# Two-layer graph kernel: layer 0 keeps its attention matrix unnormalised and scales in PSUM, takes one exponential, and forms several products in plain f32

### Which function is being tuned?

```python
# layer 0
Xw = X @ Wv + bv
sj = Xw @ aw[:d, 0]; si = Xw @ aw[d:, 0]
e = leaky_relu(sj[:, None, :] + si[:, :, None] + ab[0], negative_slope=0.2)
alpha = A * exp(e)
transition = alpha / (sum(alpha, axis=-1, keepdims=True) + 1e-12)
H = 0; Xk = X
for k in range(3):
    H = H + Xk @ Wk[k] + bk[k]
    Xk = transition @ Xk
x = layernorm(X + relu(H))
# layer 1
query = x @ Wq_w.T + Wq_b; keyt = x @ Wk_w.T + Wk_b; value = x @ Wv_w.T + Wv_b
weight = adj * exp(query @ keyt.T)
weight = weight / sum(weight, axis=2, keepdims=True)
out = layernorm(x + weight @ value)
```

### What does the change do?

- Layer 0: alpha stays unnormalised. `az` multiplies it with z, which has a column of ones, so that the row sum comes as column 256 of the product. The inverse scales the product in place in PSUM (`scale_u`, on ScalarE or VectorE), and x W1 is added to it by later matmuls that accumulate; for h `scale_h` on VectorE scales and adds the bias, and x W0 is accumulated after it. So the x part now comes after the T part. The row-sum matmuls, the transposes that spread the inverse, `t_all` and the split of T are gone, as is the bias matmul of each graph.
- Leaky ReLU is one ScalarE function (Prelu), followed by one exponential over the pair, and `s_columns` is on ScalarE.
- In plain f32, with no hi and lo parts: z of graphs 0 and 1, M, all of the products weights times values, and G, scores and values of the last pair.
- The key bias of layer 1 enters as a bias of the exponential. The epsilon of the layer norms goes into the statistics instead of an addition. The buffers in SBUF are no longer rings.
- `columns` and the biases are loaded from ScalarE's queue, the other loads are reordered, and so are the lists of all engines.

```diff
@@ constants
-WARM_UP = 6
-Z_COLS = D + 4
+Z_COLS = D + 2
+PLAIN_Z = 2
@@ sync: order of the loads
-wv0t, cols, w2, xt(0) by graph, w1, adjt(0), xt(1), wq1, wk1, w0, bias, x(0), v, bv, adjt(1), x(1), xt/adjt/x(2), xt/adjt/x(3)
+wv0t, w2, xt(0) by graph, xt(1), adjt(2), wq1, wk1, adjt(0), w1, w0, x(1), xt(2), adjt(1), xt(3), adjt(3), x(3), x(0), x(2), v
+            act.dma_start(cols[:], columns).then_inc(ld_cols, 16)
@@ scalar
-                for g in range(PG):
-                    nc.scalar.activation(e_full[:, r, g], spread_of(p)[:, g], ACT.Exp, bias=s_cols[:, r, g, 0:1])
-                    last = nc.scalar.activation(e_slope[:, r, g], spread_of(p)[:, g], ACT.Exp,
-                                                bias=s_cols[:, r, g, 2:3], scale=SLOPE)
+                    last = nc.scalar.activation(e_all[:, g], spread_of(p)[:, i], ACT.Prelu, bias=s_cols[:, g, 0:1],
+                                                alpha=SLOPE)
+            def exp_(p):
+                nc.scalar.activation(e_all[:, pair], e_all[:, pair], ACT.Exp).then_inc(e_set[p], 1)
+            def scale_u(g):
+                act.wait_ge(row_inv_set, g + 1)
+                nc.scalar.activation(u_of(g), u_of(g), ACT.Copy, scale=row_inv[:, g:g + 1]).then_inc(u_scaled[g], 1)
@@ vector
-                nc.vector.tensor_tensor(e_max[:, r], e_full[:, r], e_slope[:, r], ALU.max).then_inc(e_max_set, 1)
-                nc.vector.tensor_tensor(t_all[:, r], alpha[:, r], spread_of(p), ALU.mult).then_inc(t_set, 1)
+            def row_sum_(g):
+                dve.wait_ge(az_mm, g + 1)
+                nc.vector.tensor_scalar(row_sum[:, g:g + 1], layer0_of(g)[:, D:D + 1], ROW_EPS, None,
+                                        ALU.add).then_inc(row_sum_set, 1)
+            def scale_h(g):
+                dve.wait_ge(au_mm, g + 1)
+                nc.vector.scalar_tensor_tensor(out=h_of(g), in0=h_of(g), scalar=row_inv[:, g:g + 1], in1=bias_all[:, 0],
+                                               op0=ALU.mult, op1=ALU.add).then_inc(h_scaled, 1)
@@ tensor
-            def row_sum_(p): ...
-            def spread_inv(p): ...
-            def u_x(g): split_product(u_of(g), xt_of(g), weights(D, 2 * D), True, False)
-            def u(g): split_product(u_of(g), [(t_hi[:, r, i], t_lo[:, r, i])], [(z_hi[:, r, i], z_lo[:, r, i])], False, True)
+            def plain_product(to, stationary, moving):
+                for n, (s, m) in enumerate(zip(stationary, moving)):
+                    last = mm(to, s, m, start=n == 0, stop=n == len(stationary) - 1, skip_group_check=True)
+                return last
+            def az(g):
+                pe.wait_ge(z_lo_set, g + 1)
+                if g % PG == 0:
+                    pe.wait_ge(a_lo_set[g // PG], 1)
+                split_product(layer0_of(g)[:, 0:V_COLS], [(a_hi[:, g], a_lo[:, g])], [(zv_hi[:, g], zv_lo[:, g])],
+                              True).then_inc(az_mm, 1)
+            def u_x(g):
+                pe.wait_ge(u_scaled[g], 1)
+                split_product(u_of(g), xt_of(g), [(w1_hi[:, c], w1_lo[:, c]) for c in range(C)], False).then_inc(u_mm, 1)
+            def au(g):
+                pe.wait_ge(u_lo_set, g + 1)
+                split_product(h_of(g), [(a_hi[:, g], a_lo[:, g])], [(u_hi[:, g], u_lo[:, g])], True).then_inc(au_mm, 1)
+            def h_x(g):
+                pe.wait_ge(h_scaled, g + 1)
+                split_product(h_of(g), xt_of(g), [(w0_hi[:, c], w0_lo[:, c]) for c in range(C)], False).then_inc(h_mm, 1)
@@ tensor: z of graphs 0 and 1, and the output product of layer 1
+                if g < PLAIN_Z:
+                    last = plain_product(layer0_of(g)[:, 0:Z_COLS], [xt_in[:, p, i, c] for c in range(C)],
+                                         [wz_raw[:, c] for c in range(C)])
-                split_product(vo_of(g)[:, 0:V_COLS], [(wt_hi[:, r, i], wt_lo[:, r, i])],
-                              [(v_hi[:, r, i], v_lo[:, r, i])], True, True).then_inc(o_mm, 1)
+                last = plain_product(o_of(g)[:, 0:V_COLS], [alpha[:, g]], [v_plain[:, g]])
@@ tensor: the list of steps
-            score_weights(); score_bias(); z_(0); z_(1); u_x(0); spread_s(0); u_x(1); z_(2); z_(3)
-            row_sum_(0); spread_s(1); spread_inv(0); m_products(); u(0); u(1); u_x(2); row_sum_(1); h_x(0)
-            h(0); spread_inv(1); h_x(1); h(1); u_x(3); u(2); u(3); z_(4); z_(5); h_x(2); spread_s(2)
...
-            values(6); last_g(0); last_g(1); values(7); o(4); o(5); scores(6); scores(7); den_mm(6)
-            den_mm(7); o(6); o(7)
+            warm_up(8); score_weights(); score_bias(); z_(0); z_(1); bias_products(); spread_s(0); z_(2); z_(3)
+            m_products(); az(0); spread_s(1); az(1); u_x(0); u_x(1); az(2); au(0); az(3); au(1); h_x(0); h_x(1)
+            u_x(2); u_x(3); z_(4); au(2); z_(5); x1_transposes(0); au(3); spread_s(2); h_x(2); h_x(3); g_(0); z_(6)
...
+            g_(2); au(7); o(2); o(3); h_x(7); vs(4); last_transposes(6); vs(5); last_g(6); o(4); values(6)
+            last_transposes(7); o(5); scores(6); last_g(7); values(7); scores(7); den_mm(6); o(6); den_mm(7); o(7)
```

More of the change, by code:

```diff
@@ L92, in two_layer_graph_kernel @@
         xt_in = sb("xt_in", [128, PAIRS, PG, C, N])
-        x_in = sb("x_in", [128, PAIRS, PG, D])
-        adjt_in = sb("adjt_in", [128, PAIRS, PG, N])
+        x_in = sb("x_in", [128, GRAPHS, D])
+        adjt_in = sb("adjt_in", [128, GRAPHS, N])
         xt_hi, xt_lo = (sb(n, [128, PAIRS, PG, C, N], F32R) for n in ("xt_hi", "xt_lo"))
[L98 to L101, removed]
@@ L120, in two_layer_graph_kernel @@
[L120 to L125, removed]
+        s_cols = sb("s_cols", [128, GRAPHS, 2])
+        zv_hi, zv_lo = (sb(n, [128, GRAPHS, V_COLS], F32R) for n in ("zv_hi", "zv_lo"))
@@ new lines, in two_layer_graph_kernel @@
+        e_all, alpha = (sb(n, [128, GRAPHS, N]) for n in ("e_all", "alpha"))
+        a_hi, a_lo = (sb(n, [128, GRAPHS, N], F32R) for n in ("a_hi", "a_lo"))
+        row_sum, row_inv = (sb(n, [128, GRAPHS]) for n in ("row_sum", "row_inv"))
+        u_hi, u_lo = (sb(n, [128, GRAPHS, D], F32R) for n in ("u_hi", "u_lo"))
+        y_all = sb("y_all", [128, GRAPHS, D])
+        stats1, stats2 = (sb(n, [128, GRAPHS, 9]) for n in ("stats1", "stats2"))
+        mean_var1, mean_var2 = (sb(n, [128, GRAPHS, 2]) for n in ("mean_var1", "mean_var2"))
@@ L129, in two_layer_graph_kernel @@
+        k_bias, e_c, den, den_inv, o_scale = (
+            sb(n, [128, GRAPHS]) for n in ("k_bias", "e_c", "den", "den_inv", "o_scale"))
         layer0 = psum("layer0", [128, LAYER0_BANKS, BANK])
@@ L235, in two_layer_graph_kernel @@
+        last_x1t_set, last_g_set = (
+            {g: sem(f"{n}{g}") for g in range(LAST, GRAPHS)} for n in ("last_x1t_set", "last_g_set"))
+        w_set, v_plain_set, y_out_set = (
+            [sem(f"{n}{g}") for g in range(GRAPHS)] for n in ("w_set", "v_plain_set", "y_out_set"))
         block = ctx.enter_context(nc.Block())
@@ new lines, in s_columns, with leaky @@
+            def s_columns(g):
+                act.wait_ge(z_mm, g + 1)
+                if g == 0:
+                    act.wait_ge(s_const_set, 3)
+                nc.scalar.activation(s_cols[:, g], layer0_of(g)[:, D:Z_COLS], ACT.Identity,
+                                     bias=s_half[:]).then_inc(s_cols_set, 1)
+            def high_z(g):
+                act.wait_ge(z_mm, g + 1)
+                nc.scalar.copy(zv_hi[:, g, 0:D], z_of(g)).then_inc(z_hi_set, 1)
+            def leaky(p):
+                act.wait_ge(s_spread_mm, p + 1)
+                for i in range(PG):
+                    g = PG * p + i
+                    last = nc.scalar.activation(e_all[:, g], spread_of(p)[:, i], ACT.Prelu, bias=s_cols[:, g, 0:1],
+                                                alpha=SLOPE)
+                last.then_inc(leaky_set, 1)
@@ new lines, in exp_, with high_a @@
+            def exp_(p):
+                pair = slice(PG * p, PG * p + PG)
+                act.wait_ge(leaky_set, p + 1)
+                nc.scalar.activation(e_all[:, pair], e_all[:, pair], ACT.Exp).then_inc(e_set[p], 1)
+            def high_a(p):
+                pair = slice(PG * p, PG * p + PG)
+                act.wait_ge(alpha_set[p], 1)
+                nc.scalar.copy(a_hi[:, pair], alpha[:, pair]).then_inc(a_hi_set, 1)
+            def scale_u(g):
+                act.wait_ge(row_inv_set, g + 1)
+                nc.scalar.activation(u_of(g), u_of(g), ACT.Copy, scale=row_inv[:, g:g + 1]).then_inc(u_scaled[g], 1)
@@ new lines, in alpha_, with low_a @@
+            def alpha_(p):
+                pair = slice(PG * p, PG * p + PG)
+                dve.wait_ge(e_set[p], 1)
+                dve.wait_ge(adjt_loaded[p], 16)
+                nc.vector.tensor_tensor(alpha[:, pair], adjt_in[:, pair], e_all[:, pair],
+                                        ALU.mult).then_inc(alpha_set[p], 1)
+            def low_a(p):
+                pair = slice(PG * p, PG * p + PG)
```

(103 more changed lines are left out.)

901 lines of the change are left out of this document (329 added, 572 removed).

### What did one profiled run look like?

How to read it: one execution, slowest core, us unless ns; L and a number is a source line. 1 busy time by engine, 2 the same in 40 slices (tenths; PEclk the granted TensorE clock), 3 DMA queues, 4 the chain that set the end, 5 groups by cost and what they waited for, 6 DMA issues and landing times.

```text
span 70.7 us, 1381 instructions; the slowest of 8 cores (69.2 to 70.7 us)
## 1 busy us (share of the span) xinstructions
PE 60.8 (86%) x426; PEld 55.5 (79%) x426; DVE 51.0 (72%) x197; ACT 35.4 (50%) x102; POOL 29.5 (42%) x51
## 2 busy tenths in 40 slices
PE   4959399999999998999999999999999999968000
PEld 1249198988999996999989899999998999946000
DVE  1001716576999799199879599897999899997950
ACT  5103718677366263474286870473079838751300
POOL 4004414226400437972030693300595749657150
PEclk9999999999999999999999999999999999995555
DMA  0899899999710000000000000000002100022044
GB/s 0 137 223 235 245 288 351 287 296 234 284 57 12 0 5 0 0 0 0 0 14 0 0 0 0 0 0 0 0 0 101 57 0 5 0 79 74 0 158 139
DMA packets 4651, 5.79 MB, mean 82 GB/s; under 512 B 609, under 2 KB 3108, under 8 KB 4644
## 3 DMA queue, kind: packets, MB, share of 16 engines
q1 hardware_dynamic: 4644, 5.71, 28.3%
HBM read 4.66 MB, written 1.05 MB: 81 GB/s over the span
## 4 chain that ended last, share of the span: by engine, by line
PE 59%; DVE 18%; DMA 5%; issue 4%; POOL 4%; ACT 3%; POOLq 1%; SPq 1%; DVEq 0%; ACTq 0%
PE layer L872 30%; PE vo_banks L872 9%; PE xg_bank L872 6%; DMA cols<-in_columns 5%; PE sp_bank L901 3%; DVE y L806 3%; PE xg_bank L1012 2%; POOL x_bv L350 2%; POOL rstd L370 2%; DVE x L738 2%; PE sp_bank L953 2%; DVE stats L813 1%; PE sp_bank L968 1%; PE layer L991 1%; PE sp_bank L960 1%
## 5 line engine op out<-in xcount | busy, mean ns | idle before, releaser
L872 PE MATMUL layer<-w_hi,xt_hi 128*128 128x256 f32 (+1 forms) x48 | 15.4, 322 | 1.2 <-DVE w_lo L573 1.1
L872 PE MATMUL layer<-w_lo,xt_hi 128*128 128x256 f32 (+1 forms) x48 | 14.2, 296 | 0.0
L872 PE MATMUL layer<-w_hi,xt_lo 128*128 128x256 f32 (+1 forms) x48 | 14.2, 295 | 0.0
L872 PEld LDWEIGHTS layer<-w_hi,xt_hi 128*128 128x128 f32 x48 | 9.9, 206 | 1.8 <-issue 1.7
L872 PEld LDWEIGHTS layer<-w_lo,xt_hi 128*128 128x128 f32 x48 | 9.9, 206 | 0.0
L872 PEld LDWEIGHTS layer<-w_hi,xt_lo 128*128 128x128 f32 x48 | 9.8, 203 | 0.0
L350 POOL TENSOR_TENSOR x_bv<-x,bv_all 128x256 f32<-128x256 f32 x8 | 5.7, 731 | 9.0 <-DVE y L806 4.9
L466 ACT ACTIVATE gv_hi<-xg_bank,u_col 128x256 fp32r<-128x256 f32 x6 | 2.5, 473 | 7.5 <-PE xg_bank L872 7.5
L339 POOL TENSOR_TENSOR rstd<-var_eps,minus_half 128x2 f32<-128x2 f32 x4 | 2.8, 705 | 6.0 <-DVE var_eps L721 6.0
L370 POOL TENSOR_TENSOR rstd<-var_eps,minus_half 128x1 f32<-128x1 f32 x8 | 4.5, 570 | 1.9 <-DVE var_eps L823 1.8
L452 ACT CAST u_hi<-layer 128x256 fp32r<-128x256 f32 x8 | 3.0, 375 | 4.1 <-PE layer L872 4.1
(11 more groups left out here) (190 smaller groups left out, 200.8 us busy)
## 6 DMA issues: line engine op xcount, KB each, us to landing
wk_raw<-in_Wk SPq DMA_DIRECT2D x4, 256.0 KB, 6.1
x_in<-in_x SPq DMA_DIRECT2D x4, 256.0 KB, 8.7
out<-y_out SPq DMA_DIRECT2D x8, 128.0 KB, 1.7
xt_in<-in_xt SPq DMA_DIRECT2D x3, 256.0 KB, 8.8
adjt_in<-in_adjt SPq DMA_DIRECT2D x4, 128.0 KB, 8.4
wv0t_raw<-in_Wv0t SPq DMA_DIRECT2D x1, 256.0 KB, 3.5
xt_in<-in_xt SPq DMA_DIRECT2D x2, 128.0 KB, 4.5
wq_raw<-in_Wq SPq DMA_DIRECT2D x1, 256.0 KB, 6.6
```

The costliest lines, as they stand in the source:

```text
L872: last = mm(to, s, m, start=start and n == 0, stop=stop and n == len(terms) - 1, skip_group_check=True)
```

### What were the times without the change?

| | us |
|---|---|
| time, median of 3 runs (72.24 to 73.22) | 72.89 |
| span of the profiled execution (slowest core; cores 69.2 to 70.7) | 70.7 |
| PE busy (426 matmuls) | 60.8 (86%) |
| DVE busy (197 instructions) | 51.0 (72%) |
| ACT busy (102) | 35.4 (50%) |
| POOL busy (51) | 29.5 (42%) |
| 5.79 MB of DMA, nearly all of it in the first 20 us | |

### Did it help?

New time over old: 0.9416, so faster.

The changed kernel is faster: its time is 0.9416 of that of the kernel before (95% interval 0.9285 to 0.9546), which on 72.89 us is 68.6 us. In some executions, the profiled one of the changed kernel among them (cores 0 and 1), two cores ran at a lower granted clock and took some 4 us longer; such runs are left out of the ratio, and two undisturbed runs took 67.96 and 68.94 us.

A forecast was written before the change was run, and what follows sets the result against it. The prediction took TensorE to bound the kernel from about 17 to 55 us. From 72.9 us it took 2.0 at the start, 1.5 in the middle and 1.7 at the end: 67.7 us, between 64.5 and 71.5 us.

The forecast's parts named there:

- TensorE as the limit: Whole kernel: TensorE bounds it from about 17 to 55 us, the chain of waits lying on it almost without a break.
- The start: Opening: z of graphs 0 and 1 begins 1.7 us earlier and runs 0.8 us faster; part goes back, 2.0 us counted.
- The price of plain z: Opening, z of graphs 0 and 1: four f32 matmuls of 258 columns take about 2.1 us, against 2.94 us for twelve split.
- The middle: Layer 0 on TensorE: 2.5 us of matmuls and transposes gone, 1.0 us lost to new waits, net 1.5 us gained.
- The row-sum term: Middle, TensorE: eight row-sum matmuls, four pieces in 0.34 us, are gone, as part of the 2.5 us removed.
- Plain f32 products: Middle, TensorE: a plain product at 0.24 us for 256 columns beats three split ones at 0.35 us; nothing counted.
- the forecast's second case: Plain f32 products on TensorE: if one costs twice 0.24 us, it is a little dearer than three split ones at 0.35 us.
- The end: Last pair's chain: low parts of weights, values, x1 transposed and G leave it, 1.7 us gained.
- The slower side: TensorE waits some 1.5 us in each of four pairs, f32 takes four passes: 75 us; slower by over 2%: chance 0.10.

### Why was the prediction right, and where its terms were off?

The forecast was 67.7 us (64.5 to 71.5), from 72.9 us less 2.0 at the start, 1.5 in the middle and 1.7 at the end; measured was 0.9416 of before, 68.6 us. The direction and the main cause stand as forecast: TensorE works down one fixed list, which now begins its dense part earlier and has fewer matmuls. With the 32 matmul instructions that the change takes from layer 0 put back, the undisturbed cores took 67.6 instead of 65.2 us: 2.4 us of the 4.5 us by which core 4, undisturbed in both traces, became shorter. With z (x times W2, the first product of layer 0) of graphs 0 and 1 formed from hi and lo parts again, the one core of the profile that kept its clock took 66.8 us, 1.6 us more. But that the sum came so near is in part luck: counted for the same work on core 4, the start gave 0.8 us, the middle 4.4 us, and the end lost 0.7 us, an estimate from the timelines. Two terms were too large and one too small, and they cancel.

- **TensorE as the limit (17 to 55 us, almost without a break).** The chain that ended last has one break of 4 us in it: from 24.2 to 28.3 us it lies on VectorE, which then forms y, its statistics, low parts and x1 of the first pair.

```profile
24.21 0.43 DVE y L705
...
27.04 1.19 DVE x L738 x2
```

- **The start (2.0 us forecast).** The step was that z need not wait for casts and low parts, 1.7 us, and runs 0.8 us faster, less a part that goes back. On core 4 z begins at 6.44 instead of 7.88 us, as soon as its input has landed, and ends 1.5 us earlier. The faster z holds only for cores on which its twelve split matmuls went at 0.22 us (2.94 us on core 5, the core that was read); on core 4, where they went at 0.12 us, z took about 2.2 us before and 2.1 us after. New products for the biases, which the forecast didn't count, then take 1.25 us of TensorE's list, and so the first spread of the scores is 1.6 us earlier, with one step of 0.8 us (x W1 of graph 0) moved behind it. The price of plain z was right by two errors that cancel: eight f32 instructions of 128 columns in 2.08 us were taken for eight products, but are four, and on core 5 they ran at half the rate (1.16 us on core 4); z's eight instructions, at the full rate, took 2.1 us. What of the earlier start is due to the new order of the loads was not tried.
- **The middle (1.5 us forecast, 4.4 us for the same work).** The step was that 2.5 us of bias matmuls, row-sum matmuls and transposes leave a full TensorE, and 1.0 us is lost to waits for the scalings. The matmuls are worth 2.4 us by the run above. The waits were overrated: TensorE waits 0.4 us, once, for a scaling in PSUM, and waits of 1.0 us that it had before (0.6 us for a low part of z, 0.4 us for the score columns) are gone there. The row-sum term was low, too: the count took eight instructions where the trace has sixteen, 3.5 us in all instead of 2.5 us at 0.11 us each. The rest of the 4.4 us was not separated.
- **Plain f32 products (counted as nothing).** A product of 257 columns takes 0.46 us against 0.35 us for three fp32r matmuls, so it is dearer for TensorE, as the forecast's second case had it. What it gives is latency. With the last product of layer 1 split again, TensorE's work is shorter and yet the undisturbed cores took 68.9 instead of 65.2 us; with only the first of these products moved one step back in TensorE's list, and one step each on VectorE and GpSimd moved with it, 67.3 us. So of 3.6 us, 1.6 us hung on the order of three steps, 1.1 us of them a wait at one place in TensorE's list.
- **The end (1.7 us forecast, 0.7 us later for the same work).** This term failed. The forecast took the low parts seen on the old chain as time gained in the last pair; only 0.75 us of the 1.7 us were read from rows. From the transposes of x1 of the third pair to the end the span shortened from 23.1 to 22.4 us, but 1.4 us of TensorE's work had moved ahead of that mark. Of the 0.7 us lost, TensorE took 0.4 us more for the same list: its G, scores and values are plain and dearer, and one wait of 0.8 us for a plain copy of the values is new; which of the two took more was not separated. From its last matmul to the last value it became 0.5 us shorter (3.5 to 2.9 us). The stores behind took 3.0 instead of 2.2 us: they leave in the order of the graphs, graph 3 is finished late, and five of eight leave in one row.
- **The slower side** (waits for scaling in each pair, 75 us) didn't come. What did bring 74.4 us was another thing, which the forecast never named: with z of graphs 0 and 1 split again in the changed kernel, TensorE idled 2.3 to 4.2 us ahead of z, and seven of eight cores then had a granted clock of 0.50 to 0.75 from 10 to 15 us. With the idle time filled by matmuls that nobody needs, the same kernel took 70.2 us. The changed kernel has a gap of at most 0.9 us there, since plain z starts as soon as its input lands.
- **One exponential instead of two and a maximum** is worth 0.7 us on the undisturbed cores, as much as the one wait of the second pair grew (from at most 0.2 to 0.8 us).

What stays open: the parts undone one by one (2.4, 1.6, 2.1 to 3.6, and 0.7 us) add up to 6.8 us or more, above the 4.5 us of the whole. Each was undone in lists arranged for the others, and the move of one product shows how much that place matters. The runs don't say how the 4.5 us would split in lists made anew for each, and M, G, scores and values of the last pair, the order of the loads and that of the stores were not tried by themselves.

### What carries over to other kernels?

In a kernel whose TensorE works down one fixed list, count what a change takes from that list, in instructions of the trace and not in products of the source, and then look where in the list a product waits: a product that is dearer on TensorE but ready 1 us earlier can win, and moving the waiting product by one step can be worth as much as the arithmetic. A saving read from the final chain is at best an upper bound, since new waits, dearer steps and bunched stores can move in: here 1.7 us became a loss of 0.7 us. When two timelines are compared at a mark, list what each has done by then; here that changed the middle from 2.2 to 4.4 us. And idle time of TensorE in the opening has to be priced twice, once as wait and once as clock behind it: here 1.6 to 2.3 us and 4 us.

### What was not expected of the hardware?

With z of graphs 0 and 1 split again, TensorE had 2.3 to 4.2 us without matmuls, and its granted clock from 10 to 15 us was 0.50 to 0.58 on six cores (18 instead of 32 matmuls in 5 us on one of them) and 0.75 on a seventh. It took until about 20 us, about 10 us of steady matmuls, for the slowest to return to 1.00. The length of the gap didn't decide it: a core with 3.35 us kept 1.00, one with 2.3 us fell to 0.50, and on several cores z began at the fast pace and fell only after some matmuls. Eight warm-up matmuls ahead of the scores did no more than six. In the profile of the kernel before, the matmuls of core 5 also went at 0.22 instead of 0.12 us for some 3 us while its window showed a granted clock of 1.00; on other cores with that pace the clock column showed 0.50. The distance between starts tells more than the clock column there. A store of 128 KB landed 1.7 to 1.8 us after its issue in the kernel before, and 1.8 to 2.2 us after it where five left in one row.
